# Fetching the last 848 edges' rows by SyncE in both hops of a two-layer graph network

## The chip, the cores and the metric

The kernel runs on one core of a Trainium2 chip. The metric is the time of one launch in microseconds of the device (us); shown are the median of several runs, and one execution that the hardware profiler recorded. A core has five engines with a queue of instructions each: TensorE (PE), VectorE (DVE), ScalarE (ACT), GpSimd (POOL) and SyncE (SP, which computes nothing). Transfers between the memory (HBM) and the on-chip SBUF run on 16 DMA engines; SP, ACT and POOL can issue them. An indirect transfer, whose row numbers lie in SBUF, is issued by POOL.

## The reference

100,000 nodes with 16 features, 50,000 edges that are sorted by destination. The first layer is an edge-conditioned attention, the second two SAGE convolutions ("hops") with one set of weights, each layer behind a layer norm and a ReLU.

```
h = jnp.maximum(_layernorm(x, axis=-1), 0.0)
x = x + _L0_gnn_ref(h, edge_attr_16, W_msg, b_msg, W_attn, b_attn, src, dst)   # softmax over each node's edges
h = jnp.maximum(_layernorm(x, axis=-1), 0.0)
x = x + _L1_gnn_ref(h, edge_index, W1_l, b1, W1_r, W2_l, b2, W2_r)

def _sage_conv(x, edge_index, W_l, b, W_r, num_nodes):
    src, dst = (edge_index[0], edge_index[1])
    msg_sum = jax.ops.segment_sum(x[src], dst, num_segments=num_nodes)
    deg = jax.ops.segment_sum(jnp.ones((edge_index.shape[1],), x.dtype), dst, num_segments=num_nodes)
    agg = msg_sum / jnp.maximum(deg, 1.0)[:, None]
    return agg @ W_l + b + x @ W_r
out = _sage_conv(jax.nn.relu(_sage_conv(x, edge_index, W1_l, b1, W1_r, n)), edge_index, W2_l, b2, W2_r, n)
```

## The kernel before

Edges are taken in order: 49 iterations (`NI`) of 1,024 edges (`ITE`), each of 8 tiles (`T`) of 128 edges. The last iteration holds only 848 real edges, from number 49,152 on, so 7 of its tiles are fetched (`real_tiles`). Four functions follow each other, with a barrier of all engines between them.

`setup` makes tables of row numbers and of two flags. `edge_softmax` is the first layer: it ends with `f_tab`, a table in HBM with 17 numbers a node (16 features, and as an integer the place of the node's mean in a second table, `a_tab`).

`first_hop`: POOL gathers for every edge the row of its source node, tile by tile (L805, 391 indirect transfers into `g_all`). For each iteration `i`, DVE waits for the 8 tiles, adds `x_all` (L891), and makes a layer norm in five more passes (`norm`, L262 to L299, with ACT's two small activations L287 and L289 ahead of the last). PE turns the 8 tiles (`forth`, L832), DVE runs a scan along the edges that restarts at each destination (`scan`, L904), PE turns the sums back (`back`, L841), and DVE divides (`means`, L909 and L911). SP loads the flags of the scan (`keep_b`, L790) and stores the means to `a_tab` (L793). DVE's order is scan and means of `i-1`, then norm of `i`; PE's is `back(i-1)`, `forth(i)`. The function ends when the last store has landed.

`hop_and_nodes`: POOL first gathers `a_tab` rows for every edge (L1069, 391 transfers into `stage_all`, row numbers from `g_all`), then scatters the hop's results into `ag_tab` by node (L1082, 391 transfers), all in one queue. PE, ACT and DVE work through the 49 iterations beside the gathers (`forth`, `back`; scan at L1223); SP loads the flags (L1017). Then come the nodes in 26 blocks (`BLOCKS`: 23 of 128 partitions with 32 nodes each, then three small ones of 128, 122 and 112 partitions with 16 each). For block `m`, SP loads `x` and `f_tab` ahead (L1023, L1024), then waits until enough scatters have landed (`placed` against `need[m]`, which the inputs set; POOL counts `placed` up), loads the rows of `ag_tab` (L1036) and stores the block of two before (`out`, L1041). ACT copies the loaded rows (L1109), PE turns and multiplies (L1182, L1193, L1205), ACT copies and takes the ReLU (L1115, L1122), DVE adds (L1249, L1251). The last block waits for all scatters; for these inputs 49,172 edges have a destination below node 98,208, so the block before the last waits for the last scatter too.

## Time and profile before

| | us |
|---|---|
| median of 3 runs (lowest, highest) | 2807.29 (2803.90, 2809.32) |
| the profiled execution, its own time | 2804.65 |
| its span, first to last instruction | 2802.9 |
| setup and first layer, 0 to 1272 | 1272 |
| first hop, 1272 to 1784 | 512 |
| second hop, gathers, 1784 to 2272 | 488 |
| scatters with node blocks, 2272 to 2777 | 505 |
| after the last scatter, 2777 to 2803 | 26 |

POOL is busy for 2124.5 us of the span (76%), PE for 1825.0, DVE for 1759.8, ACT for 1002.6. From 1272 us on POOL does nothing but indirect transfers; the idle time between two of them is put down to "issue" in the profile, which is time in which it waits for nothing that is seen.

### The profile page before, as it was taken

Reading aid. Unit: us, or ns where it says so; the run is one execution under the profiler, and the core shown is the slowest. Engines: PE = TensorE matmul, PEld = TensorE weight load, DVE = VectorE, ACT = ScalarE, POOL = GpSimd, SP = SyncE. Lnnn points to the kernel's source line nnn. Section 1 sums busy time; section 2 is a strip of 40 time slices with the busy share of each in tenths; the row PEclk is TensorE's granted clock in tenths of the full one; section 3 lists DMA queues with packets and bytes.
Section 4 is the critical chain, followed back from the end, with each engine's and each line's share of the span. In section 5 each row is a group of like instructions: output and inputs, shape, how many; then the busy total and the mean of one; then the engine's idle time right before and its main releaser. Section 6 shows DMA issues by size and latency. Waiting matters only on the chain. (4 is left out here: it accounts for less than half of the span.)

```text
span 2802.9 us, 24173 instructions
## 1 busy us (share of the span) xinstructions
PE 1825.0 (65%) x6014; PEld 1020.4 (36%) x6014; DVE 1759.8 (63%) x2465; ACT 1002.6 (36%) x2114; POOL 2124.5 (76%) x2138
## 2 busy tenths in 40 slices
PE   5999999999999999971222222366666634443344
PEld 2455455455455455541111111233333322222122
DVE  6999999999999999984555444322222232222221
ACT  3766766766767766750000000000000001111111
POOL 6788888888888888756777777677777777777774
PEclk9999999999999999999999999985655555556555
DMA  5331111111111111101111221111111112122221
GB/s 187 100 100 32 23 32 31 32 31 31 24 31 31 32 32 29 25 12 19 21 20 20 21 21 21 31 14 14 14 14 14 14 28 88 55 86 86 73 70 61
DMA packets 192938, 113.22 MB, mean 40 GB/s; under 512 B 137789, under 2 KB 170240, under 8 KB 191778
## 3 DMA queue, kind: packets, MB, share of 16 engines
q1 hardware_dynamic: 129086, 91.68, 11.7%
q0 software_dynamic: 62624, 19.76, 6.4%
q8 instruction: 52, 0.85, 0.1%
q14 instruction: 84, 0.69, 0.1%
q10 hardware_dynamic: 1092, 0.24, 0.0%
HBM read 72.00 MB, written 39.51 MB: 40 GB/s over the span
## 5 line engine op out<-in xcount | busy, mean ns | idle before, releaser
L1082 POOL DMA_INDIRECT ag_tab<-ag_all,row_t x391 | 384.8, 984 | 119.2 <-issue 119.2
L805 POOL DMA_INDIRECT g_all<-f_tab,src_t x391 | 379.4, 970 | 119.5 <-issue 119.5
L1069 POOL DMA_INDIRECT stage_all<-a_tab,g_all x391 | 368.9, 943 | 132.5 <-issue 118.9
L425 POOL DMA_INDIRECT f_tab<-f_all,row_t x392 | 391.3, 998 | 96.1 <-issue 91.8
L410 POOL DMA_INDIRECT x_all<-in_x,src_t x384 | 370.6, 965 | 120.2 <-issue 99.6
L563 PE MATMUL p_e<-rows,wts 17*128 17x512 f32 x392 | 402.9, 1129 | 31.0 <-ACT al L486 31.0
L558 PE MATMUL p_hb<-rows,wts 16*128 16x512 f32 x392 | 404.4, 1133 | 9.7 <-issue 3.3
L567 PE MATMUL p_wm<-rows,wts 17*128 17x512 f32 x392 | 401.4, 1125 | 3.8 <-DVE e L625 3.8
L578 PEld LDWEIGHTS p_f<-out_sum,ratio 128*128 128x128 f32 x1568 | 341.8, 330 | 152.5 <-issue 152.5
L578 PE MATMUL p_f<-out_sum,ratio 128*128 128x16 f32 x1568 | 352.2, 375 | 7.9 <-ACT f_all L505 7.9
L1223 DVE TENSOR_TENSOR_SCAN h_acc<-h_keep,h_acc,h_two 16x1024 f32<-16x1024 f32 x49 | 114.3, 2334 | 317.5 <-PE h_two L1156 301.1
L832 PE MATMUL h_pt<-ident,stage_all 128*17 128x128 f32 x392 | 91.5, 413 | 259.1 <-DVE stage_all L299 259.1
L434 POOL TENSOR_TENSOR ratio<-n,rec 128x512 f32<-128x512 f32 x171 | 217.8, 1273 | 47.3 <-DVE n L669 39.2
L640 DVE TENSOR_TENSOR_SCAN w<-p_e,w,mask_b 128x512 f32<-128x512 f32 x196 | 249.0, 1271 | 0.1
L655 DVE TENSOR_TENSOR_SCAN s<-al,s,p_p 128x512 f32<-128x512 f32 x196 | 247.9, 1265 | 0.0
L669 DVE TENSOR_TENSOR_SCAN n<-al,n,p_p 128x512 f32<-128x512 f32 x196 | 244.9, 1249 | 0.1
L485 ACT ACTIVATE p_p<-p_e 128x512 f32<-128x512 f32 x196 | 114.1, 582 | 290.0 <-DVE p_e L646 290.0
L1182 PE MATMUL h_two<-ident,n_stage 128*128 128x128 f32 x196 | 46.7, 416 | 259.7 <-issue 235.1
L287 ACT ACTIVATE h_lnv<-h_vs,epsc 128x8 f32<-128x8 f32 x49 | 14.7, 300 | 493.5 <-DVE h_vs L274 493.5
L1156 PE MATMUL h_two<-h_hid,w2g 128*16 128x128 f32 x784 | 169.9, 406 | 32.1 <-ACT h_hid L1103 32.1
L1235 DVE TENSOR_TENSOR x_all<-x_all 128x512 f32<-128x512 f32 (+1 forms) x26 | 17.3, 665 | 246.7 <-DMA x_all<-f_tab 246.7
L1099 ACT ACTIVATE h_rows<-h_four 128x256 f32<-128x256 f32 x49 | 18.8, 383 | 393.7 <-PE h_four L1144 393.7
(131 smaller groups left out, 3221.5 us busy)
## 6 DMA issues: line engine op xcount, KB each, us to landing
mask_b<-mask_d SPq DMA_DIRECT2D x49, 512.0 KB, 3.8
ag_tab<-zeros SPq DMA_DIRECT2D x8, 1568.0 KB, 8.0
x_all<-ag_tab SPq DMA_DIRECT2D x23, 512.0 KB, 3.7
f_tab<-none_rows SPq DMA_DIRECT2D x8, 833.0 KB, 9.0
x_all<-in_x,src_t POOLq DMA_INDIRECT x392, 2.4
f_tab<-f_all,row_t POOLq DMA_INDIRECT x392, 2.2
g_all<-f_tab,src_t POOLq DMA_INDIRECT x391, 2.5
stage_all<-a_tab,g_all POOLq DMA_INDIRECT x391
```

Of the source, the lines that this page charges most:

```text
L410: pool.indirect_dma_start(x_all[:, k, :], None, x, bass.IndirectOffsetOnAxis(ap=src_t[:, k:k + 1], axis=0)) \
L425: pool.indirect_dma_start(f_tab, bass.IndirectOffsetOnAxis(ap=row_t[:, k:k + 1], axis=0), f_all[:, k, :], None) \
L558: nc.tensor.matmul(p_hb[:, :], wts[H0:SK, cols], rows[H0:SK, i % 2, q, :], start=True, stop=True).then_inc(hb_ready, 1)
L563: nc.tensor.matmul(p_e[:, g % 2, :], wts[0:EK, cols], rows[0:EK, i % 2, q, :], start=True, stop=True).then_inc(wa_ready, 1)
L567: nc.tensor.matmul(p_wm[:, :], wts[M0:M0 + EK, cols], rows[M0:M0 + EK, i % 2, q, :], start=True, stop=True).then_inc(wm_ready, 1)
L578: last = nc.tensor.matmul(p_f[:, to:to + F], ratio[:, 2 * q + half, j * P:(j + 1) * P], out_sum[:, :], start=(half == 0), stop=(half == 1))
L640: nc.vector.tensor_tensor_scan(w[:, half, to + 1:to + CHUNK + 1], p_e[:, g % 2, :], mask_b[:, i % 2, lo:lo + CHUNK], w[:, half, to:to + 1] ...
L655: nc.vector.tensor_tensor_scan(s[:, g % U, :], al[:, g % 2, :], p_p[:, g % 2, :], s[:, (g + 2) % U, CHUNK - 1:CHUNK], ALU.mult, ALU.add) \
L669: nc.vector.tensor_tensor_scan(n[:, g % U, :], al[:, g % 2, :], p_p[:, g % 2, :], n[:, (g + 2) % U, CHUNK - 1:CHUNK], ALU.mult, ALU.add) \
L805: pool.indirect_dma_start(g_all[:, k, :], None, f_tab[0:N, :], bass.IndirectOffsetOnAxis(ap=src_t[:, k:k + 1], axis=0)) \
L1069: pool.indirect_dma_start(stage_all[:, k, F:LK], None, a_tab, bass.IndirectOffsetOnAxis(ap=g_all[:, k, F:XW].bitcast(i32), axis=0)) \
L1082: pool.indirect_dma_start(ag_tab, bass.IndirectOffsetOnAxis(ap=row_t[:, k:k + 1], axis=0), ag_all[:, k, :], None) \
```

## The change

In both hops the 7 gathers of the last iteration leave POOL's queue. In their place SP reads the row numbers into registers, 16 at a time, and issues one transfer per edge, 848 in each hop. In the first hop the numbers come from `src`; the places that the second hop needs are stored to `place_d` at the end and loaded again. SP's other work in the hops (flags and means) goes to ACT; in the second hop SP's first loads for the node blocks come after its 848 rows. DVE makes the norm of iteration 48 right after that of iteration 45 (`EARLY`), and PE's wait counts norms in the new order (`turn_of`). The three small blocks become 104 partitions with 20 nodes, 120 with 16 and 112 with 16.

```diff
-for parts, k in ((P, NK // 2), (122, NK // 2), (112, NK // 2)):
+for parts, k in ((104, 20), (120, 16), (112, 16)):
+LAST = (NI - 1) * ITE
+ROWS = E - LAST
+BATCH = 16
+EARLY = 3
+def turn_of(i):
+    first = NI - 1 - EARLY
+    return i + 1 if i <= first else (first + 2 if i == NI - 1 else i + 2)
...
 first_hop, sync:
-                for i in range(NI + 1):
-                    if i < NI:
-                        if i >= 2:
-                            sp.wait_ge(acc_done, i - 1)
-                        sp.dma_start(keep_b[:, i % 2, :], row_slice(keep_d, i, EK)).then_inc(keep_full[i % 2], 16)
-                    if i >= 1:
-                        sp.wait_ge(mean_done, i)
-                        sp.dma_start(table_rows(a_tab, i - 1), ag_all[:, tiles_of(i - 1), 0:F]).then_inc(stored, 16)
-                sp.wait_ge(stored, 16 * NI)
+                sp.dma_start(src_r[:, :], src[LAST:E].rearrange("(o e) -> o e", o=1)).then_inc(s_loaded, 16)
+                sp.wait_ge(s_loaded, 16)
+                numbers = [sp.alloc_register(f"source{k}") for k in range(BATCH)]
+                for e in range(ROWS):
+                    if e % BATCH == 0:
+                        sp.load(numbers, src_r[0:1, e:e + BATCH])
+                    row = sp.snap(numbers[e % BATCH], min_val=0, max_val=N - 1)
+                    t, p = (LAST + e) // P, e % P
+                    sp.dma_start(g_all[p:p + 1, t, :], f_tab[bass.ds(row, 1), :]).then_inc(rows_full, 16)
+                sp.wait_ge(rows_full, 16 * ROWS)
+                    sp.dma_start(place_d.rearrange("o (t p) -> p (o t)", p=P), g_all[:, (NI - 1) * T:NTL - 1, F].bitcast(i32)).then_inc(p_stored, 16)
+                sp.wait_ge(p_stored, 16)
 first_hop, gpsimd:
-                for i in range(NI):
+                for i in range(NI - 1):
 first_hop, scalar:
+                act.wait_ge(cleared, 4)
                 for i in range(NI):
+                    if i < 2:
+                        load_keep(i)
                     layernorm_rstd(nc, act, ls, i + 1, epsc, vs[:, :], lnv[:, :], rs[:, :])
+                    if i >= 1:
+                        store_means(i - 1)
+                        if i + 1 < NI:
+                            load_keep(i + 1)
...
+                store_means(NI - 1)
+                act.wait_ge(stored, 16 * NI)
 first_hop, tensor, forth:
-                    pe.wait_ge(ls["h"], i + 1)
+                    pe.wait_ge(ls["h"], turn_of(i))
 first_hop, vector:
-                    if i < NI:
+                    if i < NI - 1:
                         norm(i)
-                        layernorm_out(nc, dve, ls, i + 1, stage_all[:, tiles_of(i), 0:F], cc[:, :, :], rs[:, :])
+                    if i == NI - 1 - EARLY:
+                        norm(NI - 1)
 hop_and_nodes, sync:
-                load_keep(0)
-                load_keep(1)
+                sp.dma_start(place[:, :], place_d[:, 0:ROWS]).then_inc(p_loaded, 16)
+                sp.wait_ge(p_loaded, 16)
...
+                    sp.dma_start(stage_all[p:p + 1, t, F:LK], a_tab[bass.ds(row, 1), :]).then_inc(rows_full, 16)
                 sp.wait_ge(cleared, 2)
                 for m in range(S - 1):
                     load_nodes(m)
-                for i in range(2, NI):
-                    load_keep(i)
 hop_and_nodes, gpsimd:
-                for i in range(NI):
+                for i in range(NI - 1):
                     gather(i)
 hop_and_nodes, scalar:
+                load_keep(0)
                 for i in range(NI):
+                    if i + 1 < NI:
+                        load_keep(i + 1)
 hop_and_nodes, tensor, forth:
-                    pe.wait_ge(g_full[i % RING], landed(i))
+                    if i < NI - 1:
+                        pe.wait_ge(g_full[i % RING], landed(i))
+                    else:
+                        pe.wait_ge(rows_full, 16 * ROWS)
```

SP at the start of the first hop, before:

```order
L784 DMA h_dst<-in_dst 97x512
L785 DMA h_dst<-in_dst 1x336
L790 DMA h_keep<-keep_d 17x1024 x2
L793 DMA a_tab<-ag_all 128x8x16
L790 DMA h_keep<-keep_d 17x1024
```

and with the change, where `TENSOR_LOAD` fills 16 registers and `ISA` is a fused register operation that makes an address of a row number:

```order
L798 DMA h_dst<-in_dst 97x512
L799 DMA h_dst<-in_dst 1x336
L800 DMA h_src<-in_src 1x848
L806 TENSOR_LOAD h_src
L807 ISA
L809 DMA g_all<-f_tab 1x17
```

The pair of `ISA` and row transfer then stands 848 times, with a `TENSOR_LOAD` ahead of each 16; the flags and the means are gone from this queue.

DVE at the end of the first hop, before (scan and means of iteration 47, norm of 48, scan of 48):

```order
L904 SCALAR_TENSOR_TENSOR h_acc<-h_keep,h_acc,h_pt 17x1024
L909 RECIPROCAL rc_all<-h_pb 128x8
L911 TENSOR_TENSOR ag_all<-h_pb,rc_all 128x8x16
L891 TENSOR_TENSOR h_x<-g_all,x_all 128x128
L262 TENSOR_REDUCE h_sm<-h_x 128x8
L266 SCALAR_TENSOR_TENSOR h_cc<-h_sm,h_x 128x128
L270 TENSOR_TENSOR h_sq<-h_cc 128x128
L274 TENSOR_REDUCE h_vs<-h_sq 128x8
L299 SCALAR_TENSOR_TENSOR stage_all<-h_cc,h_rs 128x8x16
L904 SCALAR_TENSOR_TENSOR h_acc<-h_keep,h_acc,h_pt 17x1024
```

and with the change (norm of 47, scan and means of 47, scan of 48):

```order
L932 TENSOR_TENSOR h_x<-g_all,x_all 128x128
L274 TENSOR_REDUCE h_sm<-h_x 128x8
L278 SCALAR_TENSOR_TENSOR h_cc<-h_sm,h_x 128x128
L282 TENSOR_TENSOR h_sq<-h_cc 128x128
L286 TENSOR_REDUCE h_vs<-h_sq 128x8
L311 SCALAR_TENSOR_TENSOR stage_all<-h_cc,h_rs 128x8x16
L946 SCALAR_TENSOR_TENSOR h_acc<-h_keep,h_acc,h_pt 17x1024
L951 RECIPROCAL rc_all<-h_pb 128x8
L953 TENSOR_TENSOR ag_all<-h_pb,rc_all 128x8x16
L946 SCALAR_TENSOR_TENSOR h_acc<-h_keep,h_acc,h_pt 17x1024
```

The six passes of the norm of 48 no longer stand between the means of 47 and the scan of 48; they stand three iterations ahead.

## Rows read from the trace of the kernel before

**Rows 1.** The page's head: the span and its instructions.

```profile
span 2802.9 us, 24173 instructions
```

**Rows 2.** The page's costliest groups: POOL's transfers (count, busy us, mean ns, idle before).

```profile
L1082 POOL DMA_INDIRECT ag_tab<-ag_all,row_t x391 | 384.8, 984 | 119.2 <-issue 119.2
L805 POOL DMA_INDIRECT g_all<-f_tab,src_t x391 | 379.4, 970 | 119.5 <-issue 119.5
L1069 POOL DMA_INDIRECT stage_all<-a_tab,g_all x391 | 368.9, 943 | 132.5 <-issue 118.9
```

**Rows 3.** Timeline (start us, duration, instruction, idle before and releaser): first hop's end.

```profile
1770.62 1.18 PE L841 MATMUL h_pb<-ident,h_acc 17*128 17x17 f32 x8 [2.52 <-DVE h_acc L904]
...
1772.08 0.29 DVE L911 TENSOR_TENSOR ag_all<-h_pb,rc_all 128x128 f32<-128x128 f32 x1
...
1772.59 0.29 DVE L891 TENSOR_TENSOR h_x<-g_all,x_all 128x128 f32<-128x128 f32 x1 [0.23 <-DMA g_all<-f_tab,src_t]
...
1775.22 1.86 PE L832 MATMUL h_pt<-ident,stage_all 128*17 128x128 f32 x8 [3.43 <-DVE stage_all L299]
1777.13 2.33 DVE L904 TENSOR_TENSOR_SCAN h_acc<-h_keep,h_acc,h_pt 17x1024 f32<-17x1024 f32 x1 [2.05 <-PE h_pt L832]
...
1784.60 0.94 POOL L1069 DMA_INDIRECT stage_all<-a_tab,g_all  x1 [13.65 <-POOLq L779]
```

**Rows 4.** Timeline: DVE from the norm of iteration 45 to that of 46.

```profile
1745.71 0.29 DVE L299 SCALAR_TENSOR_TENSOR stage_all<-h_cc,h_rs 128x128 f32<-128x128 f32 x1 [0.61 <-ACT h_rs L289]
1748.06 2.33 DVE L904 TENSOR_TENSOR_SCAN h_acc<-h_keep,h_acc,h_pt 17x1024 f32<-17x1024 f32 x1 [2.05 <-PE h_pt L832]
...
1753.50 0.29 DVE L891 TENSOR_TENSOR h_x<-g_all,x_all 128x128 f32<-128x128 f32 x1 [1.39 <-DMA g_all<-f_tab,src_t]
```

**Rows 5.** Timeline: transfers issued by SP (SPq) and ACT (ACTq), small ones and stores.

```profile
2.92 0.26 SPq L168 DMA_DIRECT2D wts<-in_L_gnn_b_attn  x1
...
1275.68 0.46 SPq L785 DMA_DIRECT2D h_dst<-in_dst  x1
...
1376.81 0.44 ACTq L816 DMA_DIRECT2D w2g<-in_L_gnn_W_l  x1
1377.29 0.44 ACTq L816 DMA_DIRECT2D w2n<-in_L_gnn_W_r  x1
...
2774.47 0.43 SPq L1041 DMA_DIRECT2D out<-n_o  x1
```

**Rows 6.** DMA queues from 1379 to 1380 us: ACT's queue (packets, MB, share).

```profile
q10 hardware_dynamic: 11, 0.00, 0.7%
```

**Rows 7.** Timeline: last gather of the second hop, first scatter, PE at iteration 48.

```profile
2271.42 0.94 POOL L1069 DMA_INDIRECT stage_all<-a_tab,g_all  x1 [0.30 <-issue]
...
2272.66 1.00 POOL L1082 DMA_INDIRECT ag_tab<-ag_all,row_t  x1 [0.30 <-issue]
...
2274.85 0.69 PE L1144 MATMUL h_four<-ident,stage_all 128*128 128x128 f32 x2
```

**Rows 8.** Timeline: the small blocks' loads (SPq L1036) and ACT's copies (L1109).

```profile
2769.01 0.34 SPq L1036 DMA_DIRECT2D x_all<-ag_tab  x1
...
2771.71 0.42 ACT L1109 ACTIVATE n_stage<-x_all 128x256 f32<-128x256 f32 x1 [0.81 <-DMA x_all<-ag_tab]
...
2775.44 0.95 POOL L1082 DMA_INDIRECT ag_tab<-ag_all,row_t  x1 [0.30 <-issue]
...
2777.61 0.27 SPq L1036 DMA_DIRECT2D x_all<-ag_tab  x1
...
2780.94 0.35 SPq L1036 DMA_DIRECT2D x_all<-ag_tab  x1
2785.23 0.42 ACT L1109 ACTIVATE n_stage<-x_all 128x256 f32<-128x256 f32 x1 [6.08 <-DMA x_all<-ag_tab]
...
2790.34 0.41 ACT L1109 ACTIVATE n_stage<-x_all 128x256 f32<-128x256 f32 x1
```

**Rows 9.** One stretch of 1 us: length, busy times, PE clock, DMA share, GB/s.

```profile
2784.00:2785.00 1.00, 0.00 (x0) 0.00 (x0) 0.00 (x0) 0.00 (x0) 0.00 (x0) 0.50 0.13 47
```

More of the change, by code:

```diff
@@ L121, in gnn_program @@
             need = hsb("need", [1, NT], i32)
-            first_hop(nc, gate, pool_gate, dst, w1l, b1, w1r, w2l, b2, w2r, ones3, w1, b1c, w2g, w2n, b2r, f_tab, a_tab, keep_d, ident, epsc, src_t, need, x_all, g_all, stage_all, ag_all, rc_all)
-            hop_and_nodes(nc, gate, pool_gate, x, f_tab, a_tab, ag_tab, keep_d, out, ident, epsc, ones3, w1, b1c, w2g, w2n, b2r,
+            first_hop(nc, gate, pool_gate, src, place_d, dst, w1l, b1, w1r, w2l, b2, w2r, ones3, w1, b1c, w2g, w2n, b2r, f_tab, a_tab, keep_d, ident, epsc, src_t, need, x_all, g_all, stage_all, ag_all, rc_all)
+            hop_and_nodes(nc, gate, pool_gate, place_d, x, f_tab, a_tab, ag_tab, keep_d, out, ident, epsc, ones3, w1, b1c, w2g, w2n, b2r,
                           row_t, need, x_all, g_all, stage_all, ag_all, rc_all)
@@ L785, in _ @@
                 sp.dma_start(dstn[full:NC, 0:E - full * CHUNK], dst[full * CHUNK:E].rearrange("(c e) -> c e", c=1)).then_inc(d_loaded, 16)
-                for i in range(NI + 1):
-                    if i < NI:
-                        if i >= 2:
-                            sp.wait_ge(acc_done, i - 1)
-                        sp.dma_start(keep_b[:, i % 2, :], row_slice(keep_d, i, EK)).then_inc(keep_full[i % 2], 16)
-                    if i >= 1:
-                        sp.wait_ge(mean_done, i)
-                        sp.dma_start(table_rows(a_tab, i - 1), ag_all[:, tiles_of(i - 1), 0:F]).then_inc(stored, 16)
-                sp.wait_ge(stored, 16 * NI)
+                sp.dma_start(src_r[:, :], src[LAST:E].rearrange("(o e) -> o e", o=1)).then_inc(s_loaded, 16)
[8 more added lines that the diff above has]
+                sp.wait_ge(rows_full, 16 * ROWS)
+                with nc.allow_non_contiguous_dma(reason="one number of each row"):
+                    sp.dma_start(place_d.rearrange("o (t p) -> p (o t)", p=P), g_all[:, (NI - 1) * T:NTL - 1, F].bitcast(i32)).then_inc(p_stored, 16)
+                sp.wait_ge(p_stored, 16)
             @block.gpsimd
@@ L887, in norm @@
                 def norm(i):
-                    dve.wait_ge(g_full[i % RING], landed(i))
-                    if i > 0:
-                        dve.wait_ge(ls["cent"], i)
-                    nc.vector.tensor_tensor(x1[:, :, :], g_all[:, tiles_of(i), 0:F], x_all[:, tiles_of(i), :], ALU.add).then_inc(x1_done, 1)
-                    dve.wait_ge(x1_done, i + 1)
-                    if i > 0:
-                        dve.wait_ge(ls["h"], i)
-                    layernorm_stats(nc, dve, ls, i + 1, x1[:, :, :], sm[:, :], cc[:, :, :], sq[:, :, :], vs[:, :])
+                    if i < NI - 1:
+                        dve.wait_ge(g_full[i % RING], landed(i))
+                    else:
+                        dve.wait_ge(rows_full, 16 * ROWS)
+                    n = turn_of(i)
+                    if n > 1:
+                        dve.wait_ge(ls["cent"], n - 1)
+                    nc.vector.tensor_tensor(x1[:, :, :], g_all[:, tiles_of(i), 0:F], x_all[:, tiles_of(i), :], ALU.add).then_inc(x1_done, 1)
+                    dve.wait_ge(x1_done, n)
+                    if n > 1:
+                        dve.wait_ge(ls["h"], n - 1)
+                    layernorm_stats(nc, dve, ls, n, x1[:, :, :], sm[:, :], cc[:, :, :], sq[:, :, :], vs[:, :])
+                    layernorm_out(nc, dve, ls, n, stage_all[:, tiles_of(i), 0:F], cc[:, :, :], rs[:, :])
                 def scan(i):
@@ L939, in _, with hop_and_nodes @@
                         needs()
-def hop_and_nodes(nc, gate, pool_gate, x, f_tab, a_tab, ag_tab, keep_d, out, ident, epsc, ones3, w1, b1c, w2g, w2n, b2r,
+def hop_and_nodes(nc, gate, pool_gate, place_d, x, f_tab, a_tab, ag_tab, keep_d, out, ident, epsc, ones3, w1, b1c, w2g, w2n, b2r,
                   row_t, need, x_all, g_all, stage_all, ag_all, rc_all):
@@ L979, in hop_and_nodes @@
         n_rows = sb("n_rows", [P, KG * P])
+        place = n_rows[0:1, 0:ROWS].bitcast(i32)
         n_hid = sb("n_hid", [P, KG * P])
@@ L1041, in store @@
                     sp.dma_start(nodes(out, m), at(o_b, m)).then_inc(stored[k], 16)
-                load_keep(0)
-                load_keep(1)
+                sp.dma_start(place[:, :], place_d[:, 0:ROWS]).then_inc(p_loaded, 16)
+                sp.wait_ge(p_loaded, 16)
+                numbers = [sp.alloc_register(f"place{k}") for k in range(BATCH)]
+                for e in range(ROWS):
+                    if e % BATCH == 0:
+                        sp.load(numbers, place[0:1, e:e + BATCH])
+                    row = sp.snap(numbers[e % BATCH], min_val=0, max_val=EP + P - 1)
+                    t, p = (LAST + e) // P, e % P
+                    sp.dma_start(stage_all[p:p + 1, t, F:LK], a_tab[bass.ds(row, 1), :]).then_inc(rows_full, 16)
                 sp.wait_ge(cleared, 2)
@@ L1138, in forth @@
                 def forth(i):
-                    pe.wait_ge(g_full[i % RING], landed(i))
+                    if i < NI - 1:
+                        pe.wait_ge(g_full[i % RING], landed(i))
+                    else:
+                        pe.wait_ge(rows_full, 16 * ROWS)
                     if i > 0:
```

26 lines of the change are left out of this document (19 added, 7 removed).

## The prediction

> **What bounds the kernel now.** I read the page first, then the busy time by stage, the timeline at each seam, and the waits of SP. From 1272 us on POOL's queue of indirect transfers sets the pace: three groups of 391, 943 to 984 ns each, and before each one about 0.3 us of "issue", that is waiting for nothing [rows 2]. The last gather of the second hop starts at 2271.42, the first scatter at 2272.66, with no other work between them [rows 7], so what leaves POOL there leaves the time. One gather costs (2271.42 - 1784.60) / 390 = 1.248 us [rows 3, 7]. At two seams POOL is not the last: at the end of the first hop it stands idle for 13.65 us until the barrier opens [rows 3], and behind the last scatter, which starts at 2775.44, come another 26.5 us up to the span's end at 2802.9 [rows 1, 8]. Each seam needs its own sum.
>
> **First hop: what the earlier norm gives.** Before, DVE ends the means of iteration 47 at 1772.37, waits 0.23 us for the last gather and makes the norm of 48 from 1772.59; PE turns it from 1775.22, and the scan starts at 1777.13 [rows 3]. With the change the gathers end seven earlier, but the norm of 47 still starts when its own tiles land, as before, so everything up to PE's `back` of 47 keeps its time. That ends at 1770.62 + 1.18 = 1771.80. The turning of 48 can then follow at once, as the norm of 48 is long done: 1771.80 + 1.86 + 0.05 = 1773.71 for the scan in place of 1777.13, a gain of 3.42. So of the seven gathers' 8.7 us only the norm's length is won here: the last iteration still has to pass through PE and DVE after the 47th. The last store goes out from ACT, whose issue takes 0.44 us against SP's 0.43 [rows 5]; I take 0.1 us for a later wake-up. Sum: **-3.3 us**.
>
> **First hop: edits that lie beside other work.** The norm of 48 between iterations 45 and 46 runs where DVE waited for PE: norm 45 ends at 1746.00, the scan of 45 starts at 1748.06, after 2.05 us of idle time [rows 4]. From 1772.59 to the end of its last pass is about 2.5 us, so it pushes that scan back by some 0.4 us, and the next norm had 1.39 us of waiting for its gather to swallow it. Cost nothing; without that cover it would be 2.5 us. Flags and means on ACT are two issues of 0.44 us an iteration behind the two small activations, on an engine that has nothing else in this hop; the store waits for means that DVE makes ahead of the norm that ACT waits for next, and the five DVE passes of a norm take longer than the two issues. Nothing. In the second hop the flag load stands ahead of ACT's copy of the same iteration, and the scan that releases it is over before PE has turned back and forth; nothing either.
>
> **The 848 rows on SP: the price that decides.** Before, no transfer takes its address from a register, so its price is bounded by neighbours. A single-row transfer took 0.26 us (L168) and 0.46 us (L785); ACT's run of twenty small loads starts one each 0.48 us [rows 5]. That run also shows that small transfers do not queue up: the last was issued at 1377.29 + 0.44, and from 1379 to 1380 the queue moved its last 11 packets [rows 6]. For the register load and the register operation there is only one far bound: between the end of a store at 2774.90 and the next load at 2777.61 SP does one such load, two such operations, and waits for a scatter [rows 5, 8], so a load is under 2.71 us, or 0.17 us a row when shared by 16. The ends are 0.26 and 0.48 + 0.17 = 0.65 us a row, the operation in it. I take 0.50 (0.40 for the transfer, 0.05 each for the other two), an estimate nearer to ACT's run, as rows too come back to back. That is 424 us a hop.
>
> How much is free? In the first hop SP can begin about 1276.14 + 2.7 = 1278.9 (its numbers must land; 2.7 us is what a load took, 2769.01 to 2771.71 [rows 5, 8]), and the last row must have landed when DVE reaches the norm of 48 at 1746.0 [rows 4]: (1746.0 - 2.7 - 1278.9) / 848 = **0.548 us a row**. In the second hop PE needs them for iteration 48 at 2274.85 [rows 7]: (2274.85 - 2.7 - 1787.3) / 848 = 0.572; and there lateness costs little, as only the last scatter needs that iteration, some 500 us on. SP's first node loads now stand behind the rows, but they are wanted only after iteration 48. So at 0.50 both are hidden, with 43 us to spare in the first hop.
>
> **Second hop: seven gathers fewer.** Scatters follow directly, and the means they need are far ahead: 7 x 1.248 = **-8.7 us**.
>
> **The last blocks.** Block 23 (128 partitions) is loaded at 2769.01 and ACT copies it at 2771.71, 2.70 us later. Block 24 (122 partitions, 244 KB against 256) is loaded at 2777.61 and copied only at 2785.23, 7.62 us later, having waited 6.08 us for that load; and in the last microsecond of it the DMA engines are 13% busy, which is two of sixteen [rows 8, 9]. If 120 partitions load like 128, ACT copies at 2780.31. The last block's copy follows 5.11 us behind (2785.23 to 2790.34 [rows 8]), now at 2785.4, provided its own load has landed. That one is issued after block 23's store, at 2780.94; block 23 with 20 nodes in place of 16 makes this later by at most a quarter of the 9.2 us since its copy, so 2780.94 + 2.3 + 2.7 = 2785.9 at worst. So the end moves by 4.4 to 4.9: **-4.9 us**. The trace alone allows anything from 0 (120 behaves like 122) to this.
> The Trainium skill, page "DMA: Bandwidth & Descriptors", section "Why a DMA increments its semaphore by 16 and not by 1", says that a transfer runs on the largest number of engines up to 16 that divides the slower dimension. By that rule 122 gives two engines, as the 13% agrees with, 120 gives 15 and 104 gives 13, and the sum is the full 4.9 us.
>
> **The sum.** -3.3 - 8.7 - 4.9 = -16.9 us. Against the profiled execution's own 2804.65 that is 2787.7; that execution lies 2.6 us under the median of the runs, 2807.29, so for a median I say 2807.29 - 16.9 = **2790.4**. Its own range, with 1.5 us of spread on each term and the 2.6 between execution and median, is 2785 to 2796.
>
> **Rivals.**
> *SP is too slow in the first hop (slower).* Over 0.548 us a row DVE stands at the norm of 48 in its queue, and behind it the scan of 45 and all later norms; POOL has finished and the barrier waits. At 0.64 the rows land at 1278.9 + 543 + 2.7 = 1824, 78 us late; the remaining iterations then run without the gather waits, which gives back about 3, and the other two terms 13.6, so 2807 + 78 - 3.3 - 3 - 13.6 = 2865. It eats the whole gain from 0.568 us a row. For it: the upper end of the bounds is 0.65, and nothing in the trace shows a register address. Against it: single rows at 0.26.
> *POOL's transfers get slower beside the rows (no change).* Means go from 943 ns where SP is nearly idle to 984 in the scatters [rows 2]. If the second hop's gathers rose to the first's 970, 384 x 0.027 = 10.4, and the first's to 984, 384 x 0.014 = 5.4: together 15.8, leaving -1.1, so 2806. For it: five times as many transfers as before start on the same DMA engines. Against it: these are 68 bytes each, POOL's time is its own issue, and a gather waits only for those of four iterations before.
> The Trainium skill, same page, section "Issuing engines are not separate DMA queues", speaks for it: transfers from SP, ACT and POOL end on the same 16 engines and interleave, so that issuing elsewhere saves only issue time. The trace's price for that is the 15.8 us above.
> *The small blocks gain nothing.* If partition counts that are no multiple of 16 are slow as such, block 23 becomes slow as well: its load grows by up to 4.9, which delays the last block's by as much; the end stays or gets some us later, -12 to -8, so 2795 to 2799.
>
> **How the numbers follow.** Forecast 0.58; small blocks or the first hop's seam without gain 0.10 (2795 to 2800); POOL slower 0.09 (2801 to 2812); SP too slow 0.19 (beyond 2812, mostly 2820 to 2870); better than 2784, 0.04. A measurement of this kernel tells about 0.2% (5.6 us) from no change. Faster by more: 0.58 + 0.10 + 0.04 and a little of the third, 0.72; within: 0.08; slower: 0.20. The range leaves out the better end and SP's rival: 2784 to 2812.
>
> **What would show it.** SP's row transfers start less than 0.548 us apart and end before 1746; the second hop's gathers keep 1.25 us a piece and number 384; the scan of 48 starts at once behind the turning of 48, near 1773.7; block 24's copy comes some 2.7 us after its load is issued. It would be wrong if DVE's norm of 48 shows a long wait for SP's transfers, if the gathers' mean rises by 20 ns or more, or if block 24 still waits 6 us.

## The result, and the profile after

The changed kernel takes 2787.20 us (median of 4 runs, 2782.53 to 2790.67) where the kernel before takes 2807.94 (4 runs, 2803.90 to 2809.32): a ratio of 0.9927, with a 95% interval of 0.9909 to 0.9945. The prediction was 2790.4. Its total came out, but partly by luck: of its three terms two came out, and the third, the seam of the first hop, did not. There nothing was won, and a gain beside it that was not foreseen took its place. Each ratio below is to the kernel before as it was run beside that kernel, so the time before differs a little from one experiment to the next.

The stretches of the program, from the starts of gathers and scatters on POOL's timeline in one profiled execution of each kernel (us). "Gathers 1" runs from the start of the first to the start of the 384th gather of the first hop, "seam" from there to the second hop's first gather, "gathers 2" from there to the first scatter, "end" from the start of the last scatter to the span's end. "Long" counts the gathers of the first hop over 1.02 us. The kernels from the third row on are those of the experiments.

| kernel | gathers 1 | long | seam | gathers 2 | scatters | end | span |
|---|---|---|---|---|---|---|---|
| before | 488.48 | 34 | 23.44 | 488.06 | 502.78 | 27.46 | 2802.9 |
| changed | 482.90 | 18 | 23.79 | 479.73 | 503.91 | 22.74 | 2785.2 |
| e1, place store moved | 480.69 | 10 | 20.03 | 479.51 | 503.47 | 22.61 | 2778.4 |
| e2, and norm of 48 last again | 484.55 | 22 | 23.24 | 479.42 | 503.43 | 24.49 | 2787.6 |
| e3, blocks only | 489.52 | 39 | 23.38 | 489.05 | 507.62 | 22.55 | 2805.2 |
| e4, block of 107 | 487.94 | 39 | 23.32 | 488.05 | 503.31 | 31.82 | 2807.3 |
| e5, second hop only | 487.77 | 34 | 23.47 | 479.43 | 503.18 | 27.64 | 2793.3 |
| e6, first hop only | 482.91 | 19 | 20.09 | 488.11 | 504.98 | 27.16 | 2795.5 |
| e7, load per 8 rows | 481.25 | 12 | 24.75 | 480.41 | 504.90 | 22.56 | 2786.1 |
| e11, load per 4 rows | 480.97 | 11 | 66.48 | 479.38 | 503.94 | 24.30 | 2827.0 |
| e10, load per 2 rows | 487.30 | 35 | 268.73 | 479.42 | 507.80 | 22.43 | 3037.9 |
| e8, before without counts | 480.00 | 10 | 23.26 | 488.08 | 504.98 | 27.10 | 2795.5 |
| e9, e1 without counts | 479.50 | 9 | 19.96 | 479.42 | 504.73 | 22.64 | 2778.7 |
| e12, before, count shifted | 482.12 | 26 | 23.38 | 488.02 | 501.13 | 27.09 | 2793.5 |

From before to changed: gathers 1 -5.58, seam +0.35, gathers 2 -8.33, scatters +1.13, end -4.72, and the first gather starts 0.55 sooner: -17.7, the difference of the spans.

POOL's groups in the changed kernel, which answer to [rows 2]:

```profile
L1128 POOL DMA_INDIRECT ag_tab<-ag_all,row_t x391 | 386.0, 987 | 119.1 <-issue 119.1
L824 POOL DMA_INDIRECT g_all<-f_tab,src_t x384 | 367.0, 956 | 117.5 <-issue 117.5
L1115 POOL DMA_INDIRECT stage_all<-a_tab,g_all x384 | 362.7, 944 | 139.6 <-issue 116.7 <-POOLq L793 22.8
```

The second hop's gathers kept their length (944 ns against 943), the first hop's became shorter (956 against 970). SP's rows in the first hop, by line: the register operation that makes the address (`ISA` above), a move and the transfer, then the register loads (shortest, median and longest in ns, first and last start):

```profile
L807 SPq FUSED_REGOPS  x848: 44/44/64, 1289.4 to 1717.8; - x170
L809 SPq MOVE g_all<-f_tab x848: 29/29/42, 1289.6 to 1717.9; - x170
L809 SPq DMA_DIRECT2D g_all<-f_tab x848: 224/225/293, 1289.6 to 1718.0; - x170
...
L806 SPq TENSOR_LOAD <-h_src x53: 1141/1236/1666, 1288.2 to 1710.1; - x53
```

A row takes (1718.0 - 1289.6) / 847 = 0.506 us. What SP waited for in the first hop (total, times, longest):

```profile
SPq L793 <- DMA place_d<-g_all: 12.8, 1, 12.8
SPq L806 <- DMA h_src<-in_src: 8.7, 1, 8.7
```

The end of the first hop, on DVE, PE and POOL, which answers to [rows 3, 4]:

```profile
1735.35 0.29 DVE L932 TENSOR_TENSOR h_x<-g_all,x_all 128x128 f32<-128x128 f32 x1 [7.56 <-DMA g_all<-f_tab,src_t]
1746.25 0.33 DVE L932 TENSOR_TENSOR h_x<-g_all,x_all 128x128 f32<-128x128 f32 x1
1761.15 0.28 DVE L932 TENSOR_TENSOR h_x<-g_all,x_all 128x128 f32<-128x128 f32 x1
1771.19 2.33 DVE L946 TENSOR_TENSOR_SCAN h_acc<-h_keep,h_acc,h_pt 17x1024 f32<-17x1024 f32 x1 [1.28 <-PE h_pt L869]
...
1768.15 1.18 PE L878 MATMUL h_pb<-ident,h_acc 17*128 17x17 f32 x8 [2.52 <-DVE h_acc L946]
1769.26 1.89 PE L869 MATMUL h_pt<-ident,stage_all 128*17 128x128 f32 x8
...
1755.03 0.94 POOL L824 DMA_INDIRECT g_all<-f_tab,src_t  x1 [0.30 <-issue]
1778.82 0.94 POOL L1115 DMA_INDIRECT stage_all<-a_tab,g_all  x1 [22.85 <-POOLq L793]
```

The norm of 48 stands at 1746.25 without a wait, and the turning of 48 follows that of 47 at once, as the change wants it. But the norm of 44, at 1735.35, waited 7.56 us for its gathers, and from there to the norm of 47 DVE waits for gathers no more: it is behind them. What SP did just ahead of that wait is the store of the 896 places, issued at 1720.48. The DMA view of 1721 to 1724 (packets, megabytes and share of the 16 engines by queue: q10 is ACT's, q0 POOL's, q1 SP's with the store of the places; then the issues, with the time from issue to landing):

```profile
q10 hardware_dynamic: 1031, 0.07, 49.6%
q0 software_dynamic: 39, 0.01, 49.0%
q1 hardware_dynamic: 912, 0.00, 15.6%
...
g_all<-f_tab,src_t POOLq DMA_INDIRECT x3, 10.7
```

POOL's queue is busy for half of the time with 39 packets, and its gathers land 10.7 us after their issue. From 1400 to 1500 that was 3.1 us, and in the kernel before 2.5. ACT's queue carries its store of means and its load of flags there, as in every iteration; from 1710 to 1720, with one of each and no store of places, the gathers landed in 3.2 us.

The tail, which answers to [rows 8]: block 24's load on SP, and ACT's copies of blocks 24 and 25:

```profile
2764.63 0.37 SPq L1076 DMA_DIRECT2D x_all<-ag_tab  x1
2767.55 0.41 ACT L1163 ACTIVATE n_stage<-x_all 128x256 f32<-128x256 f32 x1 [1.34 <-DMA x_all<-ag_tab]
2772.66 0.41 ACT L1163 ACTIVATE n_stage<-x_all 128x256 f32<-128x256 f32 x1
```

Block 24 is copied 2.92 us behind the issue of its load (7.62 before).

### The profile page after: what moved, and what is told of

Read it like the earlier page. It is cut to its first block and busy times, and to the rows that moved or that the text cites. A ratio compares the mean times of both kernels' runs of the same rounds, so it can differ in the third digit from the quotient of the medians.

```text
span 2785.2 us, 29367 instructions
## 1 busy us (share of the span) xinstructions
PE 1830.6 (66%) x6019; PEld 1025.5 (37%) x6019; DVE 1759.6 (63%) x2465; ACT 1003.6 (36%) x2115; POOL 2110.2 (76%) x2124
## 3 DMA queue, kind: packets, MB, share of 16 engines
q14 instruction: 125, 1.02, 0.1%
## 5 line engine op out<-in xcount | busy, mean ns | idle before, releaser
L1115 POOL DMA_INDIRECT stage_all<-a_tab,g_all x384 | 362.7, 944 | 139.6 <-issue 116.7
L824 POOL DMA_INDIRECT g_all<-f_tab,src_t x384 | 367.0, 956 | 117.5 <-issue 117.5
L667 DVE TENSOR_TENSOR_SCAN s<-al,s,p_p 128x512 f32<-128x512 f32 x196 | 248.7, 1269 | 0.0
L1292 DVE TENSOR_TENSOR x_all<-x_all 128x512 f32<-128x512 f32 (+2 forms) x26 | 17.3, 667 | 234.6 <-DMA x_all<-f_tab 234.6
```

The source lines that it names most:

```text
L667: nc.vector.tensor_tensor_scan(s[:, g % U, :], al[:, g % 2, :], p_p[:, g % 2, :], s[:, (g + 2) % U, CHUNK - 1:CHUNK], ALU.mult, ALU.add) \
L824: pool.indirect_dma_start(g_all[:, k, :], None, f_tab[0:N, :], bass.IndirectOffsetOnAxis(ap=src_t[:, k:k + 1], axis=0)) \
L1115: pool.indirect_dma_start(stage_all[:, k, F:LK], None, a_tab, bass.IndirectOffsetOnAxis(ap=g_all[:, k, F:XW].bitcast(i32), axis=0)) \
```

## The experiments

### What holds the end of the first hop: the store of the places

The theory: the store of 896 single numbers holds up POOL's gathers, and that eats the seam's gain. e1 moves it behind the barrier, to SP's start in the second hop; e2 also gives the norm of 48 its old place. (The semaphore `p_stored` moves along; not shown.)

```diff
 first_hop, sync:
-                    sp.dma_start(place_d.rearrange("o (t p) -> p (o t)", p=P), g_all[...]).then_inc(p_stored, 16)
-                sp.wait_ge(p_stored, 16)
 hop_and_nodes, sync, ahead of the load of place:
+                    sp.dma_start(place_d.rearrange("o (t p) -> p (o t)", p=P), g_all[...]).then_inc(p_stored, 16)
+                sp.wait_ge(p_stored, 16)
 e2 besides:
-EARLY = 3
+EARLY = 0
```

> The changed kernel, with one edit: the store of the 896 places moves from the end of SP's queue in the first hop to SP's start in the second. Theory A (that store, of 4-byte numbers, holds POOL's gathers up in the DMA queues: they landed in 10.7 us beside it, in 3.2 before, and DVE waited 7.56 us at iteration 44): no gather wait of DVE over 3.5 us after iteration 1; from the start of the 384th gather to the second hop's first gather 20.2 us instead of 23.8; first hop 3.6 us shorter; median 2783 to 2784; the second hop's first gathers land late, and nothing at the end shows it. Theory B (DVE is late at the end of the first hop because the norm of iteration 48 is put between the others): the stretch stays at 23.8 us, median as for the change, 2787.

> The kernel of e1 with the norm of iteration 48 back at its place behind iteration 47 (EARLY 0). Theory A with the prediction's first term: the norm stands again between the means of 47 and the scan of 48, so the stretch from the start of the 384th gather to the second hop's first gather grows by 2.5 to 3.4 us against e1 (to about 23). Theory B: it shrinks or stays, as three iterations get rid of the inserted passes.

e1: 2785.47 us, ratio 0.9916 (0.9903 to 0.9930) to before. The seam is 20.03 (23.79 with the store), within 0.2 of what was expected; the median is 1.5 us above the expected 2783 to 2784. From 1721 to 1724 its gathers landed like this, and the norms of the last iterations and the last scan on DVE read:

```profile
g_all<-f_tab,src_t POOLq DMA_INDIRECT x4, 2.4
```

```profile
1745.26 0.36 DVE L929 TENSOR_TENSOR h_x<-g_all,x_all 128x128 f32<-128x128 f32 x1 [1.27 <-DMA g_all<-f_tab,src_t]
...
1755.12 0.29 DVE L929 TENSOR_TENSOR h_x<-g_all,x_all 128x128 f32<-128x128 f32 x1 [1.20 <-DMA g_all<-f_tab,src_t]
...
1765.18 2.33 DVE L943 TENSOR_TENSOR_SCAN h_acc<-h_keep,h_acc,h_pt 17x1024 f32<-17x1024 f32 x1 [1.29 <-PE h_pt L866]
```

DVE again waits 1.2 us for the gathers of 47: it is no longer behind them. In the second hop the store costs nothing that can be seen (gathers 2 479.51 against 479.73), although it holds POOL's transfers there too: from 1772 to 1785, beside it, 288 of their packets take 36.7% of the engines' time, and from 1785 to 1800, behind it, 384 take 8.0%. Nothing that sets the pace waits for those gathers. So the store as it is holds POOL's gathers up; whether by its 896 pieces or otherwise was not tested. e1 is the fastest kernel here that still counts its edges, but by whole times its interval and the changed kernel's overlap; the 3.8 us are shown in the stretch. e2, one run: seam 23.24, 3.21 more than e1 (expected 2.5 to 3.4). So the norm that is made sooner is worth what the prediction said, when nothing else is in its way. Of e2's 2789.37 us, 1.9 lie in the end, which no other kernel with these blocks but e11 shows. It is PE's, in the block ahead of the small ones; e2 (3.67 in e11 too) and e1:

```profile
2759.16 3.67 PE L1262 MATMUL h_back<-w2n,n_hid 128*128 128x64 f32 x16
```

```profile
2751.20 2.00 PE L1262 MATMUL h_back<-w2n,n_hid 128*128 128x64 f32 x16
```

Over the five us around these products the granted TensorE clock was 0.50 in e2 (1.2 GHz throughout) and 0.83 in e1 (part of them at 2.4 GHz), though PE did the same turnings and products just before them. Why it rose in one and not in the other is open.

### What the last blocks give, and why

```diff
 e3, on the kernel before:
-for parts, k in ((P, NK // 2), (122, NK // 2), (112, NK // 2)):
+for parts, k in ((104, 20), (120, 16), (112, 16)):
 e4, on the kernel before:
-for parts, k in ((P, NK // 2), (122, NK // 2), (112, NK // 2)):
+for parts, k in ((104, 22), (107, 16), (112, 16)):
```

> The kernel before with the small blocks of the change alone (104 x 20, 120 x 16, 112 x 16). Theory C (122 partitions load on two DMA engines, 120 on fifteen): block 24's copy on ACT comes 2.7 to 3.1 us after its load is issued instead of 7.6, the stretch from the last scatter's start to the span's end is 22.7 us instead of 27.5, median 4.7 us under the kernel before. Rival: the gain at the end in the change came from SP's emptier queue or from other times of the last blocks, and here the stretch stays over 26 us.

> The kernel before with other small blocks: 104 partitions of 22 nodes, 107 of 16, 112 of 16. Only block 24's number of partitions is unlike the run with 104, 120 and 112 (107 is a prime). Theory (the load runs on as many engines as divide the partitions, so 107 on one): a load of 214 KB on one engine takes longer than the 244 KB on two of the kernel before (7.62 us from issue to copy); with about 2 us of fixed time, 5.5 us on two engines become about 9.7 on one, so the copy comes 11 to 12.5 us after the issue, and the stretch behind the last scatter is 30 to 33 us (27.46 before, 22.55 with 120). Rival (partition counts that are no multiple of 8 or 16 are slow as such, all alike, and the bytes set the rest): copy 6.5 to 7.5 us after the issue, stretch about 27.

e3: 2804.93 us against 2809.78, ratio 0.9986 (0.9977 to 0.9996); the end is 22.55, 4.9 less (4.8 were expected). In its one trace the scatters are 4.8 longer than before, which the changed kernel and e1, with the same blocks, do not show (503.9 and 503.5). The time between scatters is as before; more scatters are long (43 over 1.1 us, 34 before), and each of these, in both traces, has beside it a pass of DVE with two operands in SBUF, of which more below. e4 does not compute the last two of the 22 nodes of each partition of block 23, which touches block 24's load in nothing. It takes 2808.82 us against 2805.45 (ratio 1.0012, 1.0002 to 1.0023), and the end is 31.82. The load of block 24, its copy, and the share of the DMA engines in two microseconds just before it (the next to last column):

```profile
2778.45 0.26 SPq L1036 DMA_DIRECT2D x_all<-ag_tab  x1
```

```profile
2789.65 0.42 ACT L1109 ACTIVATE n_stage<-x_all 128x256 f32<-128x256 f32 x1 [7.86 <-DMA x_all<-ag_tab]
```

```profile
2788.00:2789.00 1.00, 0.00 (x0) 0.00 (x0) 0.00 (x0) 0.00 (x0) 0.00 (x0) 0.50 0.07 27
2789.00:2790.00 1.00, 0.00 (x0) 0.00 (x0) 0.00 (x0) 0.35 (x1) 0.00 (x0) 0.50 0.06 24
```

11.20 us, with 6 to 7% of the engines busy, which is one of sixteen; with 122 partitions it was 7.62 us and two of sixteen [rows 8, 9], with 120 it is 2.92. By the rule of the Trainium skill that the prediction cites (page "DMA: Bandwidth & Descriptors", section "Why a DMA increments its semaphore by 16 and not by 1") the prime 107 gives one engine: the trace agrees. Counts that are no multiple of 16 are not slow alike.

### What a row costs SP, and where it decides

The number of rows per register load is 16 in the changed kernel; three kernels change that one number.

```diff
-BATCH = 16
+BATCH = 8        (e7; 4 in e11, 2 in e10)
```

> The changed kernel with registers filled 8 at a time instead of 16: 106 register loads a hop instead of 53. The prediction's first rival as a mechanism: a load takes 1.24 us of SP's queue, so a row costs 0.506 + 1.24 / 16 = 0.583 us; in the first hop the last row starts near 1784 us instead of 1718, DVE waits for it at the norm of 48, and the second hop starts about 40 us later: 2825 to 2830. In the second hop the same 66 us more cost nothing. Rival: register loads run beside the transfers' issue; rows stay at 0.506 us and the time at 2787.

> The changed kernel with one register load for every 4 rows. The load of 2 took 0.73 us, of 8 0.78, of 16 1.24, so one of 4 about 0.75, 0.19 a row; the rest of a row took 0.43 to 0.47: 0.63 to 0.64 us a row, the price at which the prediction's rival gave 2865 us. Theory (that rival, with the start measured at 1289.6): rows are there at 1289.6 + 848 x 0.636 + 1 = 1830, DVE waits some 84 us for them, and the second hop's first gather comes 33 us behind that, at 1863: the first hop takes 589 to 592 us, the time is 2868 to 2874. Rival (a load's time is 0.33 + 0.057 a number, as the loads of 8 and 16 alone would have it): 0.58 us a row, 2820 to 2825.

> The changed kernel with one register load for every 2 rows in place of every 16. From loads of 1.236 us for 16 numbers and 0.783 for 8: 0.33 us + 0.057 a number, so 0.445 for 2; the rest of a row took 0.43. A row then takes 0.43 + 0.22 = 0.65 us, above the 0.548 that the prediction called free. Theory (the rival of the prediction, its formula): the rows of the first hop land at 1289.6 + 848 x 0.65 + 3 = 1844 to 1849, DVE waits for them some 100 us ahead of the norm of 48, and the second hop's first gather comes 32.5 us after that norm starts (as in the run with loads of 8), at about 1880: the first hop takes 608 us in place of 506.7. In the second hop the rows are some 70 us late for PE, which costs 0 to 20 in the end. Span 2886 to 2906, time 2888 to 2908. Rival (register loads run beside the issue of transfers, so the row keeps 0.51 to 0.54): 2787 to 2789.

The transfers and loads of the first hop in e7, e11 and e10:

```profile
L809 SPq DMA_DIRECT2D g_all<-f_tab x848: 224/225/391, 1289.3 to 1742.4; - x170
...
L806 SPq TENSOR_LOAD <-h_src x106: 697/783/1282, 1288.4 to 1738.2; - x106
```

```profile
L809 SPq DMA_DIRECT2D g_all<-f_tab x848: 224/225/333, 1288.8 to 1785.7; - x170
...
L806 SPq TENSOR_LOAD <-h_src x212: 471/557/1075, 1288.1 to 1783.5; - x106
```

```profile
L809 SPq DMA_DIRECT2D g_all<-f_tab x848: 224/264/338, 1289.1 to 1994.6; - x170
...
L806 SPq TENSOR_LOAD <-h_src x424: 646/732/1207, 1288.2 to 1993.2; - x142
```

A row takes 0.535, 0.587 and 0.833 us with loads of 8, 4 and 2 (0.506 with 16). All three expectations were off in the price: a load is no fixed cost (0.78 us for 8, 1.24 for 16), so halving the batch to 8 cost 0.03 a row and not 0.08; of 4 it took 0.557, as the line through 8 and 16 gives, and not 0.75; of 2 it took longer than of 4. Why is open. The mechanism of the prediction's slower rival, though, stands as it was put. DVE's wait for SP's rows ahead of the norm of 48, in e7, e11 and e10:

```profile
1745.71 0.29 DVE L932 TENSOR_TENSOR h_x<-g_all,x_all 128x128 f32<-128x128 f32 x1 [7.45 <-DMA g_all<-f_tab]
```

```profile
  DMA g_all<-f_tab: 48.3, 1
```

```profile
  DMA g_all<-f_tab: 251.4, 1
```

e7 takes 2787.84 us, e11 2828.82, e10 3039.71 (one run each), none within the times expected by its theory. Against e1's seam of 20.03, 7.45 us of waiting cost 4.7 in e7, 48.3 cost 46.5 in e11, and 251.4 cost 248.7 in e10: two to three us less than the wait, as the iterations behind it no longer wait for gathers. So the hop's bound lies near 0.53 us a row, and above it each nanosecond of a row costs 848 of them. In e10's second hop PE waits 208 us for the rows of iteration 48, and the scatters and the end together take 3.6 us more than in the changed kernel: lateness there costs little, as the prediction said.

### Why the first hop's gathers became faster

Nothing in the prediction gives the 5.6 us of gathers 1. Gathers 1 also vary by themselves: the changed kernel, e1 and e2 run the same instructions up to about 1720 us, and their gathers 1 take 482.90, 480.69 and 484.55. But all of these, and e6's 482.91, lie under the 487.8 to 489.5 of the four traces of kernels whose first hop has POOL's gathers and the count as before (before, e3, e4, e5). Most long gathers stand beside DVE's count of edges per block, in the first 26 iterations. The kernel before, on DVE and on POOL:

```profile
1420.99 0.69 DVE L874 TENSOR_TENSOR h_under<-h_dst,h_until 98x512 f32<-98x512 int32 x1
1421.71 0.69 DVE L876 TENSOR_REDUCE h_counts<-h_under 98x1 f32<-98x512 f32 x1
```

```profile
1419.81 0.94 POOL L805 DMA_INDIRECT g_all<-f_tab,src_t  x1 [0.30 <-issue]
1421.06 1.44 POOL L805 DMA_INDIRECT g_all<-f_tab,src_t  x1 [0.30 <-issue]
1422.80 0.94 POOL L805 DMA_INDIRECT g_all<-f_tab,src_t  x1 [0.30 <-issue]
```

The fourth gather of nearly each iteration starts 0.05 to 0.35 us behind the start of a count and takes 1.2 to 1.44 us. e8 and e9 leave the count out (of the kernel before and of e1; the thresholds are constants that hold for these inputs alone); e12 keeps it and adds work ahead of it.

```diff
 e8, e9, first_hop, vector:
-                    if i < NT:
-                        count(i)
-                    if i == NT + 2:
-                        needs()
+                    if i == 0:
...
+                        for m, v in enumerate([3, 5, 6, ..., 48, 49, 49]):
+                            nc.vector.memset(need[:, m:m + 1], v)
 e8, e9, first_hop, tensor:
-                    if i == NT + 1:
-                        pe.wait_ge(counted, NT)
...
 e12, in count(b) of the kernel before:
+                    for again in range(2):
+                        nc.vector.tensor_tensor(under[:, 0:P], dstn[:, 0:P], until[:, b:b + 1].broadcast_to([NC, P]), ALU.is_lt).then_inc(under_set, 1)
+                        dve.wait_ge(under_set, 2 * b + again + 1)
```

> The kernel before without the count of edges per block: DVE's 52 passes over 98x512 in the first hop and PE's sum of them are left out, and the 26 thresholds are written as constants that hold for these inputs alone. Theory A (a gather is stretched when it is issued beside such a pass of DVE, 34 of 391 are over 1.02 us in the kernel before, and what the changed kernel won in its first 384 gathers is that fewer meet): at most 5 gathers over 1.02 us, all before any count could run, the first 384 gathers take 477 to 479 us in place of 488.5, and the median falls by 9 to 11 us. Rival B (the gathers are slowed by SP's loads and stores of flags and means, which the change took off SP): 34 long ones stay, 488 us, median within 2 us of before.

> The changed kernel with the place store at the start of the second hop, and without the count of edges per block, as in the run above. Theory A: the first 384 gathers take the same 477 to 479 us as in the kernel before without the counts (480.7 with them), so that between these two kernels only the last 7 gathers, the seams and the last blocks are left: 20.2 to 20.5 us less (8.7 + 3.4 in the first hop's seam of 23.4, 8.3 in the second hop, 4.9 behind the last scatter, of which the first hop's 8.7 are not lost time: 3.4 + 8.4 + 4.9 = 16.7). So median 16 to 18 us below the kernel before without counts. Rival B: 480 to 481 us, and 24 us below it.

> The kernel before, with two added passes of DVE over 98x128 ahead of each count of edges (their results are overwritten), so that the count starts about 0.45 to 0.55 us later against POOL's gathers; nothing else is moved. In the traces so far a gather of the first hop that starts 0.0 to 0.5 us behind the start of a count is stretched from 0.94 to between 1.0 and 1.44 us, and in the kernel before the fourth gather of nearly each iteration up to the 25th starts 0.05 to 0.35 us behind it. Theory A (the place of the count against the gathers decides): the added work moves it out, at most 15 gathers are over 1.02 us in place of 34, the first 384 gathers take 479 to 482 us in place of 488.5, and the median falls by 6 to 9 us although DVE has more to do. Rival C (only the absence of the count helps, or the added passes stretch gathers themselves): 488 to 495 us, no gain.

Without the count the kernel before has 10 long gathers, gathers 1 take 480.00 us in place of 488.48, and it takes 2797.72 us against 2805.45 (ratio 0.9974, 0.9962 to 0.9985); 1 to 3 us less was won than expected, and at most 5 long gathers had been. e9 takes 2778.53 (0.9903, 0.9887 to 0.9920) with gathers 1 at 479.50: without the count the two kernels' gathers are alike within 0.5 us. e9 lies 19.2 us below e8 by the medians, where 16 to 18 were expected, and 16.8 by the spans of the profiled executions. So what the change won in gathers 1 is that fewer of them meet the count. e12, with more work on DVE, is faster: 2796.15 us against 2805.77, ratio 0.9966 (0.9954 to 0.9979), where 6 to 9 us less were expected; gathers 1, at 482.12, give 6.4 of the 9.6. It has 26 gathers over 1.02 us, not 15 at most, since the added passes stretch some to 1.04; but only 2 exceed 1.1, both at 1.44 to 1.45. Its rows on DVE and on POOL, with the count 0.65 us later against the gathers:

```profile
1426.60 0.61 DVE L876 TENSOR_TENSOR h_under<-h_dst,h_until 98x128 f32<-98x128 int32 x2
1427.25 0.69 DVE L878 TENSOR_TENSOR h_under<-h_dst,h_until 98x512 f32<-98x512 int32 x1
```

```profile
1426.87 0.94 POOL L806 DMA_INDIRECT g_all<-f_tab,src_t  x1 [0.30 <-issue]
1428.11 0.94 POOL L806 DMA_INDIRECT g_all<-f_tab,src_t  x1 [0.30 <-issue]
```

What moves the count in the changed kernel? DVE's norm, with the count behind it, starts when the gathers have landed, and beside SP's rows they land later. From 1300 to 1700 us, in the kernel before, the changed kernel, e5, e10 and e11:

```profile
g_all<-f_tab,src_t POOLq DMA_INDIRECT x314, 2.5
```

```profile
g_all<-f_tab,src_t POOLq DMA_INDIRECT x318, 3.3
```

```profile
g_all<-f_tab,src_t POOLq DMA_INDIRECT x314, 2.4
```

```profile
g_all<-f_tab,src_t POOLq DMA_INDIRECT x314, 2.5
```

```profile
g_all<-f_tab,src_t POOLq DMA_INDIRECT x319, 3.1
```

e5 has ACT issue flags and means but is without the rows, and has 34 long gathers; e10, with rows 0.83 us apart, has 35; e11, with 0.59, has 11. e1, e2, e6 and e9, with the rows 0.51 apart, land at 2.9 to 3.3. So it is the dense rows that delay the landing, by 0.4 to 0.9 us, a shift like the 0.65 of e12. In the kernel before 23 of the 26 counts start 0.06 to 0.31 us ahead of a gather; in the changed kernel the distance wanders from 0 to 1 us, which fits the uneven numbers of long gathers in like kernels.

### Each hop by itself

e5 and e6 are built from the changed kernel, with the old blocks in both.

```diff
 e5: first hop as before but for flags and means on ACT; place store at the start of the second hop
-EARLY = 3
+EARLY = 0
-                for i in range(NI - 1):        (first_hop, gpsimd)
+                for i in range(NI):
 e6: no place store, second hop as before but for the flags on ACT
-                for i in range(NI - 1):        (hop_and_nodes, gpsimd)
+                for i in range(NI):
```

> Only the second hop's part of the change: the places stored at the start of the second hop, 848 rows by SP there, 384 gathers by POOL; the first hop's gathers are all POOL's and the blocks are the old ones (flags and means are on ACT as in the changed kernel). Theory: 8.3 to 8.7 us less in the stretch of the second hop's gathers (479.4 to 479.8 in place of 488.1), the first hop's seam as before (23.3 from the start of the 384th gather), the stretch behind the last scatter as before (27.0 to 27.5). The first hop's 384 gathers 480 to 488, by where the counts fall. Median 8 to 12 us below before. Rival (the win of the second hop is given back by the scatters, whose node loads now start late): scatters over 506 us, under 5 us less.

> Only the first hop's part: 848 rows by SP, the norm of 48 sooner, flags and means on ACT; no place store, the second hop gathered by POOL, old blocks. Theory: seam 19.9 to 20.3 us from the start of the 384th gather (23.4 before), gathers of the first hop 480 to 483 (fewer meet the counts), the second hop 488, behind the last scatter 27.0 to 27.5: 9 to 12 us below before, where the prediction gave this part 3.3. Rival (without the place store something else stretches the end of the hop): seam 23 or more, 5 to 8 us.

e5: 2795.13 us against 2805.77, ratio 0.9959 (0.9943 to 0.9975); gathers 2 are 479.43, 8.6 less, and nothing is given back in the scatters. e6: 2797.50, ratio 0.9967 (0.9955 to 0.9979), 8.3 less where 9 to 12 were expected; seam 20.09 and gathers 1 482.91. Medians of e5, e6 and e3 add up to -10.6 - 8.3 - 4.9 = -23.8, and e1, which has all three, lies 24.3 below its kernel before. With intervals of 3 to 5 us on each, nothing shows that the parts disturb each other.

## Why the prediction was right in its total, and where it was wrong

- **Second hop, -8.7:** measured -8.33, and -8.6 alone in e5. Seven gathers at 1.248 us, and POOL's gathers did not slow down beside the rows (944 ns): the rival that had them at 970 is out.
- **The last blocks, -4.9:** measured -4.72, and -4.9 alone in e3. Block 24 is copied 2.92 us behind its load, the last copy follows 5.11 later, as worked out. The number of partitions decides, as foreseen (11.20 us with 107, e4); the rival by which counts that are no multiple of 16 are slow as such does not hold, as 120 is not.
- **First hop's seam, -3.3:** this step failed; measured +0.35. "Everything up to PE's back of 47 keeps its time" is the sentence that was wrong: from the start of the 384th gather to the end of that back it took 10.64 us before and takes 14.30 now. The part that follows was right: the scan of 48 starts 1.86 us behind the end of the back of 47, with 1.91 predicted. Among the edits "beside other work" the prediction had no line for the place store. Its issue costs 0.41 us on an idle engine and its wait holds nobody, but beside it POOL's gathers landed in 10.7 us, and DVE was late from there to the end of the hop. With the store elsewhere the term is -3.4 (e1, 23.44 to 20.03).
- **Gathers of the first hop, 0:** measured -5.58, an effect outside the prediction's sum, and luck for its total: without it the span would have fallen by 12.1, not 17.7.
- **A row on SP, 0.50 us:** measured 0.506, of other parts: 0.225 the transfer, 0.044 the register operation, 0.029 a move, 0.077 the load, and 0.131 between them. So the total was met with its terms wrong, which is luck. The start was 10.7 us later than worked out (1289.6), since `src` landed late and SP waited 8.7 us for it; the last row started at 1718.0 and was due at about 1735 (in e7 DVE stands ready for the rows at 1745.71 - 7.45 = 1738.3, and its last row, started at 1742.4, had landed at 1745.7, 3.3 later), so some 17 us were free and not 43 (40 by the prediction's own terms, as 43 leaves out its 2.7 us of landing). The slower rival's price and place are shown (e7, e11, e10); it had 0.19 because only bounds of 0.26 and 0.65 were there, and three of the four row prices measured lie inside them.
- **The norm of 48 at no cost:** right in e1, where DVE still waits 1.20 us for the gathers of 47, and its old place costs 3.21 more (e2). In the changed kernel it pushed the scan of 45 back by 0.3 us (1748.69 in place of 1746.33 + 2.05), and with DVE late no wait was left to swallow that.
- **Flags and means on ACT, nothing:** right; in e5, which has that without the rows, gathers 1 (487.77) and the seam (23.47) are as before.

## What to carry to other kernels

Cost a moved or added transfer by what runs beside it, not by its issue alone: here a store of 3.5 KB in single numbers, put where nobody waits for it, made the gathers of another queue land 8 us later, and the engine behind them did not catch up for the three iterations that were left. When the time of an engine that sets the pace changes by a little with no cause in its own work, lay its instructions against those of another engine in time before calling it noise; here a lockstep between two engines was moved by 0.65 us of work (e12). And a fetch that is free up to a price should be given its margin in that price: here 0.506 against some 0.53.

## What the runs showed of the hardware that was not expected

- In seven traces (before, changed, e1, e3, e7, e8, e12; from 1280 to 1750 us) the gathers of the first hop were sorted by what DVE was in 0.13 us behind their start, a mark chosen because it fits. In the comparing pass of the count (98x512, two operands in SBUF) the mean is 1.21 us over 88 gathers; in the summing pass of the same 0.69 us, one operand, 0.944 over 77; in the scan of 2.33 us, one of whose two streams is in PSUM, 0.943 over 609; with DVE idle 0.943 over 1112. The first three passes of a norm with two operands in SBUF (128x128 in 0.29 us) give 0.99 over 178, 0.96 over 42 and 0.98 over 44; the last, with two operands too, 0.943 over 40. In the second hop of the kernel before, sorted in the same way, the add in a node block with one operand in PSUM (L1249) has 16 scatters of at most 0.96 us, and the one with both in SBUF (L1251) 13 of up to 1.47. The Trainium skill, page "SBUF — State Buffer", section "Who interferes with whom", says that a VectorE instruction with two inputs in SBUF contends with a GpSimd instruction that reads SBUF, and that one with at most one such input does not, outside its two-port modes: the traces agree for the count, the scan, the first passes of the norm and the adds, and not for the last pass of the first hop's norm. No run took the cause apart further.
- Work that nobody needs made the kernel before faster by 9.6 us (e12).
- Loads of the small blocks from issue to copy: 122 partitions (13% of the engines' time, two of sixteen) 7.62 us, 107 partitions (6 to 7%, one) 11.20, 120 partitions 2.92.
- A load of 2 numbers to registers took 0.73 us, of 4 0.557, of 8 0.78, of 16 1.24.
